# Routed experts run unit by unit in a software pipeline, and the output projection is taken from split operands

### What is the reference?

```python
B, TQ, TK, D, H = (2, 1024, 2048, 512, 16)      # 2048 rows of 512; 8 experts, F = 256, the best 2 of each row; 2 shared experts
def _L0_xattn_ref(x_q, x_k, x_v, attn_mask, Wq, bq, Wk, bk, Wv, bv, Wo, bo, n_heads):
    ...
    scores = jnp.where(attn_mask[:, None, :, :], -jnp.inf, scores)
    A = jax.nn.softmax(scores, axis=-1)
    out = jnp.einsum('bhqk,bhkd->bhqd', A, V)
    out = out.transpose(0, 2, 1, 3).reshape(Bv, Tq, Dm)
    return jnp.einsum('btd,od->bto', out, Wo) + bo
def _expert(xf, w1, w3, w2):
    return jax.nn.silu(xf @ w1) * (xf @ w3) @ w2
def _L0_ffn_ref(x, ...):
    ...
    logits = xf @ router_w + router_b
    topk_vals, topk_idx = jax.lax.top_k(logits, BEST_K)
    ...
    gates = jax.nn.softmax(sparse, axis=-1)
    routed = jax.vmap(_expert, in_axes=(None, 0, 0, 0))(xf, routed_w1, routed_w3, routed_w2)
    routed_out = jnp.einsum('etd,te->td', routed, gates)
    shared_out = jax.vmap(_expert, in_axes=(None, 0, 0, 0))(xf, shared_w1, shared_w3, shared_w2).sum(axis=0)
    return (routed_out + shared_out).reshape(B, S, D)
x = x + _L0_xattn_ref(_layernorm(x), ctx_1024, ctx_1024, mask_BxSxS2_bk1, ..., 16)
x = x + _L0_ffn_ref(_layernorm(x), ...)
```

### What does the change do?

Routed experts: the loop over pairs becomes a pipeline by units. Between the two halves of a unit's up products stands the turn of the gated rows of the unit before, and behind the up products stand the turn of rows for the next pair and the down products of the unit before. The first unit's up products stand ahead of the loop, the last unit's turn and down products behind it; loop and table count the last pair's number instead of the number of pairs. Row loads, copies, gate products and stores are ordered by units in the same way.

Output projection: in the bodies ONE and TWO the turned rows are split into a big part (ScalarE's copy, now to float32r) and a small part (a new subtraction on VectorE), Wo is split once (ScalarE and GpSimd, step wo_split), and each block of the projection becomes three one-pass matmuls. In TWO one more product of probabilities and values stands ahead of the projection. GpSimd's sum of x and the bias (acc) moves from the step mask to a new step add_x, among the next tile's maxima.

```diff
--- before.py
+++ after.py
@@ -48,6 +48,7 @@
 PROBS_AT = RING * WEXP
+WO_BIG_AT = PROBS_AT - DC * D
@@ -119,16 +120,16 @@
     ONE: """next scores 0, start clock 12, new pv 0, new p_turn 2, old o_add, next max 0, new pv 1, new p_turn 3, old h_norm,
-            old h_turn, next max 1, next max 2, new pv 2, next exp 0, next max 3, old router, new pv 3, new o_norm, after x_turn,
+            old h_turn, next max 1, next add_x, next max 2, new pv 2, next exp 0, next max 3, old router, new pv 3, new o_norm, after x_turn,
             next p_turn 0, next exp 1, after q_proj 0, old rank, after q_proj 1, next exp 2, new o_turn, after q_proj 2,
-            after q_proj 3, after q_cast 0, next exp 3, next p_turn 1, after mask, next sums,
+            after q_proj 3, after q_cast 0, next exp 3, next p_turn 1, after mask, once wo_split, next sums,
             new o_proj 0, new o_proj 1, new o_proj 2, new o_proj 3, last o_add, last h_norm, last clock 12""",
-    TWO: """next scores 0, start clock 12, new pv 4, next max 0, new p_turn 6, next max 1, old h_turn, next exp 0, new pv 5,
+    TWO: """next scores 0, start clock 12, new pv 4, next max 0, new p_turn 6, next max 1, next add_x, old h_turn, next exp 0, new pv 5,
             next exp 1, next max 2, next max 3, old router, new p_turn 7, new pv 6, next exp 2, new pv 7, next exp 3, new o_norm,
             old rank, next scores 1, next p_turn 0, next p_turn 1, new o_turn, next max 4, next exp 4, next pv 0, next p_turn 2,
-            new o_proj 0, new o_proj 1, next max 5, next exp 5, next pv 1, next max 6, next max 7, next exp 6, after x_turn,
+            next pv 1, new o_proj 0, new o_proj 1, next max 5, next exp 5, next max 6, next max 7, next exp 6, after x_turn,
             new o_proj 2, new o_proj 3, next exp 7, new o_add, next p_turn 3, next pv 2, after q_proj 0, after q_proj 1, next sums,
-            new h_norm, after mask, after q_proj 2, after q_proj 3, after q_cast 0, next pv 3, next p_turn 4, next p_turn 5,
+            new h_norm, after mask, once wo_split, after q_proj 2, after q_proj 3, after q_cast 0, next pv 3, next p_turn 4, next p_turn 5,
             after q_cast 1, last clock 12""",
...
@@ -307,6 +309,12 @@
+        o_r = nc.alloc_sbuf_tensor_at("o_r", [P, D], F32R, offset=o_t_at)
+        o_part = [o_r[:], q_r[:, 3 * D:4 * D]]
+        wo_raw = big[:, WT_AT + 3 * DC * D:WT_AT + 4 * DC * D]
+        wo_flat = [big_r[:, at:at + DC * D] for at in (WO_BIG_AT, WT_AT + 3 * DC * D)]
+        wo_part = [part.rearrange("p (c o) -> p c o", c=DC) for part in wo_flat]
...
@@ -402,7 +411,7 @@
                         tile(width, entry_order(width), {"old": f - 1, "after": f} if b else {"after": f}, first=True, b=b)
-                        tile(width, order, {"next": f, "after": f + 1, "start": f}, first=True, b=b)
+                        tile(width, order, {"next": f, "after": f + 1, "start": f, **({} if b else {"once": f})}, first=True, b=b)
                         tile(width, order, {"new": f, "next": f + 1, "after": f + 2})
@@ -541,17 +550,20 @@
             sp.wait_ge(filled, 16 * E)
-            pairs = sp.value_load(unit_tab[0:1, PAIRS_AT:PAIRS_AT + 1], min_val=PAIRS_MIN, max_val=PAIRS_MAX)
-            def rows_load(p):
+            last = sp.value_load(unit_tab[0:1, PAIRS_AT:PAIRS_AT + 1], min_val=PAIRS_MIN - 1, max_val=PAIRS_MAX - 1)
+            pairs = last + 1
+            def rows_load(p, k):
+                row = sp.value_load(unit_tab[0:1, ds(2 * p + k, 1)], min_val=0, max_val=E * REGION)
+                sp.dma_start(rows_sb[k][:], expert_in[ds(row, P), :]).then_inc(row_in[k], 16)
+            for k in range(2):
+                rows_load(0, k)
+            with sp.Fori(1, pairs + 1) as p:
                 for k in range(2):
-                    row = sp.value_load(unit_tab[0:1, ds(2 * p + k, 1)], min_val=0, max_val=E * REGION)
-                    sp.wait_ge(r_turned, BASE + 2 * p)
-                    sp.dma_start(rows_sb[k][:], expert_in[ds(row, P), :]).then_inc(row_in[k], 16)
-            with sp.Fori(0, pairs + 1) as p:
-                rows_load(p)
+                    sp.wait_ge(r_turned, 2 * p + k)
+                    rows_load(p, k)
@@ -619,13 +631,18 @@
                         norm_x(t + 1)
-                    if step == ("x_turn" if width is WIDE else "mask"):
+                    if step == ("x_turn" if width is WIDE else "add_x"):
                         nc.gpsimd.tensor_tensor(acc[:, ds((t + 1) * D, D)], x_sb[:], bo_row[:], ALU.add).then_inc(xb_ok, 1)
...
                         mask_bias(width, bias_v[:] if width is WIDE else mask_b[:, 0:width.keys], mask_ok)
+                    if step == "wo_split":
+                        pool.wait_ge(wo_big, 1)
+                        for w in (slice(o, o + D) for o in range(0, DC * D, D)):
+                            ins = nc.gpsimd.tensor_tensor(wo_flat[SMALL][:, w], wo_raw[:, w], wo_flat[BIG][:, w].bitcast(F32), ALU.subtract)
+                        ins.then_inc(wo_ok, 1)
                     if step == "o_add":
@@ -655,7 +672,8 @@
             pool.wait_ge(plan_ok, 1)
-            pairs = pool.value_load(unit_tab[0:1, PAIRS_AT:PAIRS_AT + 1], min_val=PAIRS_MIN, max_val=PAIRS_MAX)
+            last = pool.value_load(unit_tab[0:1, PAIRS_AT:PAIRS_AT + 1], min_val=PAIRS_MIN - 1, max_val=PAIRS_MAX - 1)
+            pairs = last + 1
@@ -774,8 +792,15 @@
                         pe.wait_ge(ot_ok, t + 1)
-                        ins = nc.tensor.matmul(m_ps[:], o_t[:, n * P:(n + 1) * P], wo_t[:, n, :],
-                                               start=n == 0, stop=n == DC - 1)
+                        if width is WIDE:
+                            ins = nc.tensor.matmul(m_ps[:], o_t[:, n * P:(n + 1) * P], wo_t[:, n, :],
+                                                   start=n == 0, stop=n == DC - 1)
+                        else:
+                            pe.wait_ge(wo_ok, 1)
+                            for i, j in PRODUCTS:
+                                ins = nc.tensor.matmul(m_ps[:], o_part[i][:, n * P:(n + 1) * P], wo_part[j][:, n, :],
+                                                       start=n == 0 and (i, j) == PRODUCTS[0],
+                                                       stop=n == DC - 1 and (i, j) == PRODUCTS[-1])
                         if n == DC - 1:
@@ -882,54 +907,73 @@
             pe.wait_ge(plan_ok, 1)
-            pairs = pe.value_load(unit_tab[0:1, PAIRS_AT:PAIRS_AT + 1], min_val=PAIRS_MIN, max_val=PAIRS_MAX)
+            last = pe.value_load(unit_tab[0:1, PAIRS_AT:PAIRS_AT + 1], min_val=PAIRS_MIN - 1, max_val=PAIRS_MAX - 1)
+            pairs = last + 1
             down_bank = [m_ps, o_ps]
...
-            def last_expert(p):
-                return pe.value_load(unit_tab[0:1, ds(2 * p + (2 * UNITS_TAB + 1), 1)], min_val=1, max_val=E)
+            def words_of(p, k):
+                return pe.value_load(unit_tab[0:1, ds(2 * p + (UNITS_TAB + k), 1)], min_val=0, max_val=(RING - 1) * WEXP)
+            def expert_of(p, k):
+                return pe.value_load(unit_tab[0:1, ds(2 * p + (2 * UNITS_TAB + k), 1)], min_val=1, max_val=E)
+            def units_up(k, at, chunks):
+                for c in chunks:
+                    for i, j in PRODUCTS:
+                        ins = nc.tensor.matmul(bank[k], row_part[k][i][:, c * P:(c + 1) * P],
+                                               big_r[:, ds(at + (ring_at[j] + c * 2 * F), 2 * F)],
+                                               start=c == 0 and (i, j) == PRODUCTS[0], stop=c == DC - 1 and (i, j) == PRODUCTS[-1])
+                if DC - 1 in chunks:
+                    ins.then_inc(r_up, 1)
+            def units_turn(p, k):
+                pe.wait_ge(r_g, 2 * p + k + 1)
+                turn(p_ps[k], gated[k], FC).then_inc(r_gturned, 1)
+            def units_down(p, k, at):
+                pe.wait_ge(r_gt, 2 * p + k + 1)
+                pe.wait_ge(r_y, BASE + 2 * p)
+                for f in range(FC):
+                    for i, j in PRODUCTS:
+                        ins = nc.tensor.matmul(down_bank[k][:], gated_part[k][i][:, f * P:(f + 1) * P],
+                                               big_r[:, ds(at + (ring_at[j] + W13 + f * D), D)],
+                                               start=f == 0 and (i, j) == PRODUCTS[0], stop=f == FC - 1 and (i, j) == PRODUCTS[-1])
+                ins.then_inc(r_down, 1)
+            def unit(p, k, at, before_p, before_at):
+                pe.wait_ge(rt_ok, 2 * p + k + 1)
+                units_up(k, at, range(0, 2))
+                units_turn(before_p, 1 - k)
+                units_up(k, at, range(2, DC))
+                rows_turn(p + 1, k)
+                units_down(before_p, 1 - k, before_at)
...
             pe.wait_ge(e0_parts, 1)
-            wait_apart(pe, e_parts, last_expert(0), pe_waited)
-            with pe.Fori(0, pairs) as p:
-                at = []
-                for k in range(2):
```

(136 more changed lines are left out.)

### What does the profiler show before the change?

One profiled execution on the slowest core, in us unless ns is written; L12 is line 12 of the kernel. 1 busy time (PEld: TensorE's weight loads), 2 busy tenths in 40 slices (PEclk: granted clock), 3 DMA queues, 4 the chain that ended last, 5 costly groups with the idle time before them and its releaser, 6 DMA issues.

```text
span 789.3 us, 16047 instructions
## 1 busy us (share of the span) xinstructions
PE 718.3 (91%) x4790; PEld 576.0 (73%) x4791; DVE 465.5 (59%) x1490; ACT 255.9 (32%) x804; POOL 273.2 (35%) x329
## 2 busy tenths in 40 slices
PE   0889999988799999999987899999999989999996
PEld 0558888755668888888865577777777767888884
DVE  6455776753355566666635644445444475777775
ACT  0035566541036555666610212222222230000000
POOL 5132334421212244433215689619000052222221
PEclk9989999988989999999999999999999999999998
DMA  9550111210051011104017256535323313222332
GB/s 342 166 189 16 42 41 41 74 64 31 18 172 32 16 43 42 40 28 148 28 35 263 81 168 205 186 107 172 93 93 94 105 58 104 80 80 92 93 94 66
DMA packets 39494, 75.77 MB, mean 96 GB/s; under 512 B 7633, under 2 KB 13777, under 8 KB 38929
## 3 DMA queue, kind: packets, MB, share of 16 engines
q1 hardware_dynamic: 26688, 40.27, 15.9%
q0 software_dynamic: 7568, 25.43, 9.8%
q10 hardware_dynamic: 5184, 9.44, 3.2%
HBM read 48.65 MB, written 26.48 MB: 95 GB/s over the span
## 4 chain that ended last, share of the span: by engine, by line
PE 79%; DVE 10%; issue 4%; ACT 4%; DMA 2%; SPq 1%; POOL 0%; DVEq 0%; POOLq 0%; ACTq 0%
PE s_ps L907 13%; PE s_ps L943 10%; PE o_ps L839 10%; PE m_ps L777 8%; PE s_ps L770 7%; PE o_ps L960 5%; PE p_ps L829 5%; PE m_ps L927 4%; PE s_ps L801 3%; PE o_ps L927 3%; PE m_ps L705 3%; PE s_ps L860 2%; PE m_ps L813 2%; PE p_ps L705 2%; ACT probs L1005 1%
## 5 line engine op out<-in xcount | busy, mean ns | idle before, releaser
L907 PE MATMUL s_ps<-big_r,q_r 128*128 x432 | 103.5, 395 | 1.1 <-DVE q_r L1378 1.1
L839 PE MATMUL o_ps<-bias_v,p_sb 128*128 128x96 f32 (+2 forms) x768 | 102.5, 278 | 1.8 <-ACT p_sb L1009 1.8
L839 PEld LDWEIGHTS o_ps<-bias_v,p_sb 128*128 128x128 f32 x768 | 95.8, 195 | 8.8 <-issue 3.8
L907 PEld LDWEIGHTS s_ps<-big_r,q_r 128*128 128x128 f32 x432 | 79.8, 188 | 23.1 <-issue 7.0
L1005 ACT ACTIVATE probs<-probs,neg_max 128x128 f32<-128x128 f32 (+1 forms) x192 | 81.4, 429 | 44.5 <-DVE neg_max L1211 44.5
L1009 ACT COPY p_sb<-p_ps 128x512 f32<-128x512 f32 x96 | 54.5, 583 | 113.6 <-PE p_ps L829 113.4
L943 PE MATMUL s_ps<-big_r,q_r 128*128 128x512 f32 x336 | 81.8, 400 | 2.6 <-DVE big_r L1307 1.9
L943 PEld LDWEIGHTS s_ps<-big_r,q_r 128*128 128x128 f32 x336 | 63.2, 191 | 16.6 <-DVE big_r L1307 2.7
L636 POOL DMA_INDIRECT expert_in<-h_sb,slot_u x32 | 33.9, 1061 | 114.0 <-DVE slot_u L1263 108.3
L777 PE MATMUL m_ps<-big,o_t 128*128 128x512 f32 x128 | 64.5, 642 | 2.8 <-ACT o_t L996 2.8
L770 PE MATMUL s_ps<-x_t,big 128*128 128x128 f32 x512 | 62.4, 278 | 2.0 <-ACT x_t L993 2.0
(11 more groups left out here) (214 smaller groups left out, 1328.9 us busy)
## 6 DMA issues: line engine op xcount, KB each, us to landing
expert_out<-probs ACTq DMA_DIRECT2D x36, 256.0 KB, 2.0
big<-in_L_ffn_routed_w_dram SPq DMA_DIRECT2D x12, 512.0 KB, 7.7
big<-in_L_ffn_routed_w_dram POOLq DMA_DIRECT2D x12, 512.0 KB, 5.6
x_sb<-expert_in SPq DMA_DIRECT2D x19, 256.0 KB, 2.6
xn<-expert_in SPq DMA_DIRECT2D x19, 256.0 KB, 2.8
x_sb<-in_x_dram SPq DMA_DIRECT2D x17, 256.0 KB, 2.6
big<-in_mask_BxSxS_bk_dram SPq DMA_DIRECT2D x4, 1024.0 KB, 9.4
out_dram<-acc SPq DMA_DIRECT2D x16, 256.0 KB, 2.0
```

What stands on the lines that cost most here:

```text
L839: ins = nc.tensor.matmul(o_ps[:, h * DH:h * DH + cols], p_sb[n % 2][:, k * P:(k + 1) * P], vals[width][:, tile_k * D + h * DH:tile_k * D + ...
L907: ins = nc.tensor.matmul(bank[k], row_part[k][i][:, c * P:(c + 1) * P], big_r[:, ds(at[k] + (ring_at[j] + c * 2 * F), 2 * F)], start=c == ...
```

### How long did it take before?

| | before |
|---|---|
| device time, median of 3 | 789.89 us (786.34 to 791.8) |
| the profiled execution, its own time | 791.05 us |
| its span in the profile | 789.3 us |
| mean granted TensorE clock | 0.973 of full speed |
| TensorE matmuls (PE) busy | 718.3 us, 91% |
| TensorE weight loads (PEld) busy | 576.0 us, 73% |
| VectorE (DVE) busy | 465.5 us, 59% |
| ScalarE (ACT) busy | 255.9 us, 32% |
| GpSimd (POOL) busy | 273.2 us, 35% |
| chain that ended last | PE 79%, DVE 10%, issue 4%, ACT 4%, DMA 2% |
| up products of the routed experts, line L907 | 103.5 us in 432 matmuls |
| output projection, line L777 | 64.5 us in 128 matmuls |

### Did it help?

Slower: a run takes 6.3% more time than it did.

The changed kernel takes 839.92 us (median of 4, 838.38 to 841.77), beside 790.01 us for the kernel before; the ratio is 1.0628, with a 95% interval of 1.058 to 1.0677. It is 50 us slower. The profiled execution took 839.35 us, with a span of 837.6 us.

A forecast was written before the change was run, and what follows sets the result against it. The prediction took TensorE to bound the kernel where the change acts. From 790 us it took 10 us for the output projection and 10 us for the routed experts: 770 us, range 758 to 783 us.

The forecast's parts named there:

- TensorE setting the time of both stages: Attention with two tiles of keys and routed experts: TensorE bounds both, busy almost throughout 22.35 us a tile and 10.46 us a pair.
- TensorE's three gaps in a pair: Routed experts: loads idle 0.53 us (gate products), 0.22 us (split of the gated rows), 0.29 us (loop turn) of 10.46 us.
- the third, 0.29 us at the loop's turn: Routed experts, loop turn: this idle time stays, perhaps a little longer for the additional register loads.
- The two gaps that the pipeline removes: Routed experts: the 0.53 us and 0.22 us gaps go, with 1.3 us of up products behind each gate chain.
- the net gain that the forecast had: Routed experts: 13 us gained in 18 pairs, about 2.5 us given back by the last unit, net 10 us.
- 2.5 us were allowed for: Routed experts, end of the pipeline: the last unit stands alone and gives back about 2.5 us.
- The projection gains 0.6 us a tile, 10 us: Output projection: twelve one-pass matmuls take 2.65 us against 3.4 to 3.8; of 0.8 us a tile gained, 0.6 is counted.
- TensorE's slack of 1.4 us: Attention, ahead of xn's turn: the subtraction makes the maxima about 1.5 us later, which the slack just covers.
- The forecast's worst case, 800 us: Whole kernel: VectorE delays each tile 1.5 us, register loads stall TensorE 0.5 us a pair; slower by over 1% 0.04.

### Why was the prediction wrong?

The forecast was 770 us, 20 us faster; the kernel went from 790.0 to 839.9 us. The main cause is four register loads in a row at the turn of TensorE's loop over the experts' units: in each pass they left TensorE idle for 2.38 us, where 0.29 us had been, and a lower clock behind the gap cost 1.5 us more. A pass took 13.44 us, and 9.64 us once three of the four loads stood among the matmuls. Point by point:

**The forecast had TensorE setting the time of both stages: right for the experts.** With the loads moved TensorE was busy for 174.4 of 179.0 us of the routed stage, at full clock. In attention with two tiles of keys (body TWO) it was close to setting the time, but VectorE stood near behind, as the point on the projection shows.

**Of TensorE's three gaps in a pair, the third, 0.29 us at the loop's turn, was to stay, perhaps a little longer: wrong, and the main cause.** The forecast named the additional register loads but put them at nothing in its sum. In the kernel before, one load stood there, and the other two of a pass (541.6 and 543.5 us) stood among the matmuls, where 24 weight loads from 540.59 us on show no gap. The rows of TensorE's sequencer ran about 1 us ahead of the weight loads: the loop's branch at 549.8 us, the end of the pass's last weight load at 550.76 us. The pipeline needs the weights' place of three units at once and reads all three at the head of the pass, behind the expert's load and the branch. From the first of the four loads (550.6 us) to the next product's weight load (554.24 us) passed 3.7 us, with the sequencer 1.3 us ahead, and TensorE idles 2.4 us in each pass. With three of the four loads moved in among the matmuls, and nothing else changed, the routed stage fell from 238.7 to 179.6 us and the kernel to 781.8 us. With three loads added to the old loop over pairs, and nothing else changed, the kernel went from 790 to 849 us. So the register loads at the loop's edge are the loss, and the order by units is not. Each such load has rows FUSED_REGOPS (0.05 and 0.15 us) and SEQ_ASSERT (0.02 us) beside its own 0.30 us; no run parts these from the load itself.

**The clock: left out of the sum.** Behind the gap the granted clock is 0.62 of full speed over 4.4 us, with 0.50 from 554.8 to 558.1 us. Of the 3.80 us between a pass of the changed kernel (13.44 us) and one with the loads moved (9.64 us), 2.27 us are the idle time (2.38 less 0.11) and 1.5 us are the low clock; one of the two passes of the changed kernel that kept the full clock took 11.89 us. Keeping TensorE at work during the loads with twelve useless matmuls gave a pass of 12.22 us at full clock and a kernel of 824.7 us, faster than the changed kernel with less to do. In the changed kernel the low clock followed 14 of 16 gaps of 2.37 to 2.50 us. It is not a fixed price: in the old loop with three added loads only six of 17 gaps of about 3 us were followed by the low clock.

**The two gaps that the pipeline removes: right.** The 0.53 us ahead of the gated rows' turn and the 0.22 us ahead of the down products went. With the loads moved the stage gained 10.1 us on the loop over pairs (189.7 to 179.6 us), which is the net gain that the forecast had. The terms differ a little: a pass gained 0.82 us in place of 0.7, as the turn fell from 0.29 to 0.11 us too, and the last unit, alone, waits 2.1 us, where 2.5 us were allowed for.

**The projection gains 0.6 us a tile, 10 us: wrong.** The matmuls did get cheaper: half a tile's projection, six one-pass products at 0.22 us, takes 1.3 us, where four float32 instructions, 0.43 us apart, took 1.7 us. But with only the attention part of the change in the old kernel the time was 793.5 us, a ratio of 0.9994 to 1.009. The step that failed: VectorE's new subtraction makes the maxima of the next tile come later, and the forecast held that TensorE's slack of 1.4 us ahead of the turn of xn (the transpose of the next normed rows), which needs them, "just covers" that. In TWO, with the copy's start as zero, the maxima end at 4.00 us in place of 2.17 us, 1.8 us later and not 1.5, since VectorE stops for 1.50 us ahead of the subtraction; and TensorE, with less to do, comes to the turn of xn 0.4 us sooner, at 3.1 in place of 3.56 us. The slack became a wait of 1.03 us. Timeline of the changed kernel, one tile of TWO:

```profile
317.54 0.60 ACT L1046 CAST o_r<-m_ps 128x512 fp32r<-128x512 f32 x1
318.18 0.69 DVE L1291 TENSOR_TENSOR q_r<-m_ps,o_r 128x512 fp32r<-128x512 f32 x1 [1.50 <-ACT o_r L1046]
321.54 0.69 DVE L1134 BATCH_NORM_STATS2 ln<-x_sb 128x6 f32<-128x512 f32 x1
321.68 0.42 PEld L723 LDWEIGHTS s_ps<-ident,xn 128*128 128x128 f32 x4 [1.03 <-DVE neg_max L1271]
```

A tile of TWO went from 22.35 to 22.55 us. With the subtraction placed behind two of the maxima, so that they fill VectorE's wait, it took 21.73 us: the gain is there when the order gives it room.

**The projection in ONE, the body for one tile of keys: the forecast took no tile of it apart.** It carried what it read in TWO over to all 16 tiles. A tile of ONE took 17.36 us before (102.55 to 119.91 us) and takes 17.32 us after (101.34 to 118.66 us). The wait of TensorE for the normed rows, ahead of their turn, grew from 0.57 us to this:

```profile
110.78 0.42 PEld L723 LDWEIGHTS m_ps<-ident,h_sb 128*128 128x128 f32 x4 [1.02 <-DVE h_sb L1305]
```

The chain of waits after runs there through ScalarE's exponentials and the new copy, the subtraction, VectorE's work on the queries, the sum and the norm, and on to this turn. The subtraction put 0.69 us into that chain. A second thing stands in it, GpSimd's sum of x and the bias, which the change moved. VectorE's small copy just ahead of the normed rows took 0.17 us before, with no such sum beside it; after, it takes 0.76 us and ends with the sum:

```profile
111.37 0.17 DVE L1239 COPY stats<-ln 128x2 f32 x1
108.99 1.26 POOL L635 TENSOR_TENSOR acc<-x_sb,bo_row 128x512 f32 x1
109.52 0.76 DVE L1302 COPY stats<-ln 128x2 f32 x1
```

The first line is from the kernel before. The added 0.6 us is more than the 0.45 us by which TensorE's wait grew. Neither reading was tested by a run of its own, and what would shorten ONE stays open.

**The sum.** The attention part gave 1.7 us ahead of the routed stage in the profiled runs, the stage lost 49.0 us, and the rest took 1.0 us more: 789.3 - 1.7 + 49.0 + 1.0 = 837.6 us. The forecast's worst case, 800 us, did price the register loads, but at 0.5 us a pass, an estimate that no run shows; the gap in fact grew by 2.1 us, and the clock behind it took 1.5 us more.

### What carries over to other kernels?

Count the loads of registers (value_load) that a loop has in a row at its turn, and look at the sequencer's own rows to see how far ahead it works; one load and the branch at the turn left 0.11 to 0.29 us of idle time here, four loads 2.38 us, so spread them among the matmuls. Price a gap in every pass of a TensorE loop at its own length plus what the clock does behind it, here 2.27 and 1.5 us. Where an engine gets one more step in a cycle of engines, take the order of its steps apart and put the step where that engine would wait anyhow; the cheaper matmuls alone gained nothing here (a tile of TWO went from 22.35 to 22.55 us), and with the step moved a tile took 21.73 us. And where a step of GpSimd is moved, look at VectorE's rows beside its new place: here one small copy went from 0.17 to 0.76 us.

### What did the runs show of the hardware?

- A register load (TENSOR_LOAD) on TensorE's sequencer took 0.30 us by its own row in the changed kernel, but three value_loads in a row started 0.75 us apart: the rows FUSED_REGOPS took 0.15 us behind a load and 0.05 us ahead of the next, SEQ_ASSERT 0.02 us, and the rest is time between the rows. Three added to the old loop cost 2.7 us of idle time, 0.9 us each; there single load rows took up to 0.98 us.
- The sequencer's rows ran 1.0 to 1.3 us ahead of the weight loads: in the kernel before the branch at 549.8 us against the last weight load's end at 550.76, and in the changed kernel the first register load at 550.6 against 551.86.
- Gaps of 2.4 us, one in each pass of 13.4 us, were followed by a lower granted clock in 14 of 16 cases; in the other loop, with gaps of about 3 us (2.84 to 3.72), in six of 17. Behind two gaps of the first kernel (541.2 to 544.5 and 554.8 to 558.1 us) and one of the other (530.7 to 534.0 us) it was 0.50 of full speed for 3.3 us. What decides between them was not settled.
- VectorE's copy of 128x2 values took 0.75 to 1.22 us in all twelve tiles (six of each kernel) in which GpSimd's sum over 512 columns ran beside it, and 0.16 to 0.36 us in the 20 others. No run moves the sum alone.
